# Graph attention on eight cores: other chunks of keys, a later switch to half tiles, split steps in another place

## The chip, the cores and the metric

The kernel runs on the 8 cores of one Trainium2 chip. Each core works alone on its own 1,024 of the 8,192 queries; nothing is exchanged between cores. The metric is the time of one execution in device microseconds, that of the slowest core.

## The reference

One graph attention layer with a residual and a layer norm, all in float32, with x of 8192 x 128 and an integer 0/1 matrix adj of 8192 x 8192:

```python
Wh = h @ W
s_key = Wh @ a1
s_qry = Wh @ a2
e = leaky_relu(s_qry[:, None] + s_key[None, :], negative_slope=0.2)
scores = where(adj > 0, e, -1e9)
h_prime = softmax(scores, axis=1) @ Wh
x = layernorm(x + elu(h_prime))
```

adj is 32 MB per core as int32 and x is 4 MB; both have to be read from HBM in full.

## The kernel before

The keys are cut into 64 blocks of 128 and handled in 64 **steps**. In each step one piece of adj (128 keys on the partitions by 1,024 queries, 512 KB) goes through four engines:

- **SP** issues its transfer (L264) into one of 12 buffers. From step 12 on, the issue for step i waits until the mask of step i-12 is ready. The pieces of x, four key blocks or 256 KB each, are issued on the same queue ahead of the step that stands as the last number in the table `X_PIECES`.
- **ACT** turns the integers into a mask of 0 or 2^96 (L324), and scales one block of x, with a column that holds the scale, into z (L341).
- **DVE** makes the weights: max of the query factor r and the key's own factor u, cut by the mask (L469).
- **PE** multiplies the weights with z into PSUM, eight query tiles of 128 per step (L679). A product appears as two instructions in the trace, so a step is 16 of them.

Every engine takes its instructions strictly in the order in which they are written. **Chunks**: a softmax needs a running maximum of the key scores, and it is taken once per chunk of blocks (`CHUNKS`). For each chunk DVE scores the keys (`score`, L445, four blocks each, right after the weights of the step that the table names), PE spreads the greatest scores over the partitions (`spread`, L698, after the step in `SPREAD_AFTER`), DVE makes the exponents' arguments (`exponents`, L455 to L463, after the step in `ARGS_AFTER`), and ACT the exponentials (L330 to L333, at the step before the chunk). A chunk's sums lie in one of two sets of PSUM banks, acc_a and acc_b, in turn. `merge(c)` (L494, two instructions on DVE; for chunk 0 on ACT, L371) adds a finished chunk to the rescaled sums of the earlier ones; it stands after the weights of step END[c] + MERGE_LAG - 1. GpSimd adds up x for its mean, which is off the way of the others.

**Split steps** (`HALVED`): the mask and the weights of a step are each made in two instructions of 512 queries, and PE starts the step's first four tiles when the first half is there.

**The last chunk** works on pairs (from step `FULL` on). A pair step holds two key blocks for four of the eight query tiles: the first `PAIRS` steps for tiles 0 to 3, the rest for tiles 4 to 7. So tiles 0 to 3 are complete in the middle of the last chunk. Its weights are two instructions of 512 on DVE (L477), its mask one of 1,024 on ACT; ACT scales both blocks in the first `PAIRS` steps. The last four steps are taken by PE tile by tile. Four things belong to this part:

- `X_MEAN_AFTER`: a small product on PE (L771) after the pair step of that number.
- `BASE_AFTER`: on DVE, after the weights of that step, the mean (L542) and `base` (L545), which adds it to the rescaled earlier sums.
- `sums(0)` and `sums(1)` on DVE (L559, L562): they add the last chunk's sums of tiles 0, 1 and of tiles 2, 3 to the base. They stand after the weights of step 58 (`NB - 6`), and the weights of steps 59 to 63 stand behind them. Each waits for PE to have finished its two tiles in step FULL + PAIRS - 1: step 55 before.
- `transposes` on PE (L738), after step 58; they wait for the sums.

The end of the program (a second product with W, ELU, layer norm, store) starts on DVE with L573, after PE's first tile of the last four steps.

Of the kernel before, what the change touches and what calls it, by code (L numbers as in the profile page):

```python
# [11 lines left out]
HQ = NQ // 2  # L12
T = NQ // P
NB = N // P
CHUNKS = [T, 8, 8, 12, 12, 16]
START = [sum(CHUNKS[:c]) for c in range(len(CHUNKS))]
END = [START[c] + CHUNKS[c] for c in range(len(CHUNKS))]
NC = len(CHUNKS)


X_PIECES = [(0, 0, 4, -1), (0, 4, 8, -1)]
X_PIECES += [(1, 4 * k, 4 * k + 4, (3, 4)[k]) for k in range(2)]
X_PIECES += [(2, 4 * k, 4 * k + 4, (10, 12)[k]) for k in range(2)]
X_PIECES += [(3, 4 * k, 4 * k + 4, (16, 18, 20)[k]) for k in range(3)]
X_PIECES += [(4, 4 * k, 4 * k + 4, (26, 29, 31)[k]) for k in range(3)]
X_PIECES += [(5, 4 * k, 4 * k + 4, (38, 41, 43, 44)[k]) for k in range(4)]
DOT_SLOTS = 4
MERGE_LAG = 4
ADJ_SLOTS = 12
MASK_SLOTS = 8  # L30
W_SLOTS = 14

HALVED = list(range(24))


FULL = 48
PAIRS = (NB - FULL) // 2

BY_TILE = 4
# [14 lines left out]


SCORE_AFTER = {piece[3]: [k] for k, piece in enumerate(X_PIECES) if piece[0] > 0}
ARGS_AFTER = {6: 1, 14: 2, 22: 3, 34: 4, 46: 5}

SUM_AFTER = {1: 5, 2: 7, 3: 8, 4: 11, 5: 13, 6: 17, 7: 19, 8: 21, 9: 27, 10: 30, 11: 32, 12: 39, 13: 42, 14: 45, 15: 47}
X_MEAN_AFTER = 50  # L60
BASE_AFTER = 53
MERGE_AFTER = {END[c] + MERGE_LAG - 1: c for c in range(1, NC - 1)}

SPREAD_AFTER = {4: 1, 12: 2, 20: 3, 31: 4, 44: 5}

EXP_AFTER = {START[c] - 1: c for c in range(1, NC)}
X_LESS1_AFTER = 50
# [2 lines left out]
def blocks_of(i):  # L70

    if i < FULL:
        return [i]
    first = FULL + 2 * ((i - FULL) % PAIRS)
    return [first, first + 1]


def tiles_of(i):

    if i < FULL:  # L80
        return range(T)
    half = (i - FULL) // PAIRS
    return range(half * T // 2, half * T // 2 + T // 2)


def build(nc, x, adjT, W, WTa, out):
# [4 lines left out]
    with ctx:  # L91
# [181 lines left out]
        def _(pool):  # L273
# [15 lines left out]
            def rows_of(k):  # L289
                c, lo, hi, _ = X_PIECES[k]  # L290
                return x_all[:, START[c] + lo:START[c] + hi, :]

            for k in range(1, len(X_PIECES)):
# [5 lines left out]

                pool.wait_ge(s_wts, SUM_AFTER[k] + 1)  # L300
                nc.gpsimd.tensor_tensor(x_acc[:, :, :], rows_of(0) if k == 1 else x_acc[:, :, :], rows_of(k),  # L301
# [6 lines left out]
        def _(act):  # L308
# [18 lines left out]
            def exponentials(c):  # L327
                n, cols = CHUNKS[c], slice(START[c], END[c])
                act.wait_ge(s_arg, c + 1)
                nc.scalar.activation(u[:, cols], u_arg[:, cols], ACT.Exp, scale=-SLOPE)  # L330
                if c >= 1:
                    nc.scalar.activation(f[:, c:c + 1], f_arg[:, c:c + 1], ACT.Exp)
                nc.scalar.activation(z_all[:, cols, D], b_arg[:, cols], ACT.Exp).then_inc(s_bu, 1)  # L333
# [22 lines left out]
            for i in range(1, NB):  # L356
                if i in HALVED:
                    masks(i, 0, HQ).then_inc(s_mask_half, 1)
                    masks(i, HQ, NQ).then_inc(s_mask, 1)
                else:  # L360
                    masks(i).then_inc(s_mask, 1)
                if i < FULL + PAIRS:
                    for j in blocks_of(i):
                        scaled_x(j)
                if i in EXP_AFTER:
                    exponentials(EXP_AFTER[i])
                if i == END[0] + MERGE_LAG - 1:

# [56 lines left out]
        def _(dve):  # L425
# [12 lines left out]
            def score(k):  # L438
# [3 lines left out]
                for j in range(START[c] + lo, START[c] + hi):  # L442
                    if j >= DOT_SLOTS:
# [3 lines left out]
                        op0=ALU.mult, op1=ALU.mult, accum_out=sk[:, j:j + 1]).then_inc(s_sk, 1)  # L447
                if hi == CHUNKS[c]:
                    dve.wait_ge(s_sk, END[c])
# [32 lines left out]
            def half_weights(i, half):  # L482
                if half == 1:
                    dve.wait_ge(s_mask, i + 1)
                elif i > 0:
                    dve.wait_ge(s_mask_half, HALVED.index(i))
                weights(i, half * HQ, half * HQ + HQ).then_inc((s_wts_half, s_wts)[half], 1)
# [34 lines left out]
            for i in range(NB - 5):  # L522
                if i < FULL and chunk_of(i) != chunk:
                    chunk = chunk_of(i)
                    dve.wait_ge(s_bu, chunk + 1)
                if i in HALVED:
                    if i >= 1:
# [5 lines left out]
                for k in SCORE_AFTER.get(i, []):  # L533
                    score(k)
                if i in ARGS_AFTER:
                    exponents(ARGS_AFTER[i])
                if i in MERGE_AFTER:
                    merge(MERGE_AFTER[i])
                if i == BASE_AFTER:
                    dve.wait_ge(s_xm, 1)  # L540
# [121 lines left out]
        def _(pe):  # L662
# [20 lines left out]
            def wait_for_weights(i, t):  # L683
                if i in HALVED and t == 0:
                    pe.wait_ge(s_wts_half, HALVED.index(i) + 1)
                elif t == (T // 2 if i in HALVED else tiles_of(i)[0]):
                    pe.wait_ge(s_wts, i + 1)
# [31 lines left out]
            for i in range(FULL):  # L719
# [8 lines left out]
                last.then_inc(s_used, 1)  # L728
                if i in SPREAD_AFTER:
                    spread(SPREAD_AFTER[i])  # L730

# [22 lines left out]
            for i in range(FULL, NB - BY_TILE):  # L754
# [11 lines left out]
                if i + W_SLOTS < NB:  # L766
                    last.then_inc(s_used, 1)
                if i == X_MEAN_AFTER:
                    pe.wait_ge(s_xs, 1)
# [76 lines left out]
```

## Time and profile before

| what | value |
|---|---|
| time, median of 3 runs | 146.84 us (146.82 to 148.0) |
| the profiled execution's own time | 147.58 us |
| its span, slowest core (core 5) | 145.8 us (all cores 144.7 to 145.8) |
| PE busy | 131.6 us, 90% |
| DVE busy | 122.7 us, 84% |
| ACT busy | 101.5 us, 70% |
| granted TensorE clock, mean of the cores | 0.978 to 0.993 |
| read from HBM | 37.88 MB per core |

The span is the time from the first to the last instruction of the slowest core; 1.8 us of the profiled execution lie outside it. All times below are those of core 5 and count from its span's start. Steps 0 to 63 are found in the timelines by counting: one L324 of 1,024 (or two of 512) per step on ACT, one L469 of 1,024 or two instructions of 512 on DVE, 16 of L679 on PE.

### The profile page before, as it was taken

What the parts mean: (1) busy time and instruction counts of PE and PEld (TensorE: products, weight loads), DVE (VectorE), ACT (ScalarE), POOL (GpSimd) and SP (SyncE); (2) the same over time, 40 slices, a digit from 0 to 9 for tenths busy, and PEclk for the clock granted to TensorE, in tenths of its full rate; (3) what the DMA queues carried; (4) which work ended last, traced back from release to release, by engine and by line L of the source; (5) the groups of instructions that cost most, each with busy time, mean ns of one, the idle gap of its engine ahead of it and who ended that gap; (6) DMA issues with size and microseconds to landing.
All of it is one profiled execution on the core that took longest, in us unless ns stands there. A gap on an engine that the chain in (4) does not pass through costs nothing.

```text
span 145.8 us, 3171 instructions; the slowest of 8 cores (144.7 to 145.8 us)
## 1 busy us (share of the span) xinstructions
PE 131.6 (90%) x1104; PEld 126.9 (87%) x1104; DVE 122.7 (84%) x325; ACT 101.5 (70%) x202; POOL 21.3 (15%) x26
## 2 busy tenths in 40 slices
PE   7888999999999899989999999989999899996630
PEld 7757999999999799979999999979999899995610
DVE  0579999889989999798989798799879999965582
ACT  3259687898857877955888776488999776223562
POOL 2000004521312330031230031214300000000000
PEclk9999999999999999999999999999999999999995
DMA  4899999999999999999999999999999990000112
GB/s 124 202 310 311 358 317 299 346 359 319 340 323 294 300 296 334 354 305 329 336 346 324 336 321 267 307 326 352 345 321 330 354 319 39 0 0 0 40 36 72
DMA packets 12543, 38.61 MB, mean 265 GB/s; under 512 B 1392, under 2 KB 2288, under 8 KB 12528
## 3 DMA queue, kind: packets, MB, share of 16 engines
q1 hardware_dynamic: 12384, 38.15, 81.3%
q10 hardware_dynamic: 144, 0.26, 0.5%
q8 instruction: 9, 0.15, 0.4%
q14 instruction: 6, 0.05, 0.2%
HBM read 37.88 MB, written 0.52 MB: 263 GB/s over the span
## 4 chain that ended last, share of the span: by engine, by line
DMA 23%; DVE 20%; issue 7%; ACT 7%; PE 3%; DVEq 0%; ACTq 0%
DMA adj<-adjT 23%; DVE wts L477 10%; ACT mask L324 3%; PE acc_b L679 2%; DVE wts L469 2%; ACT z_all L341 1%; DVE stats L597 1%; DVE z_all L545 1%; DVE x_all L573 1%; DVE z_all L559 1%; ACT ln_var L393 1%; DVE x_all L590 1%; PE acc_a L748 1%; ACT x_all L377 1%; DVE dot L445 1%
## 5 line engine op out<-in xcount | busy, mean ns | idle before, releaser
L324 ACT ACTIVATE mask<-adj 128x512 bf16<-128x512 int32 (+1 forms) x86 | 68.5, 823 | 21.5 <-DMA adj<-adjT 21.0
L679 PE MATMUL acc_b<-z_all,wts 128*128 128x129 f32 x576 | 67.5, 276 | 2.6 <-DVE wts L469 2.1
L469 DVE SCALAR_TENSOR_TENSOR wts<-r_ps,u,mask 128x512 f32<-128x512 f32 (+1 forms) x72 | 63.7, 922 | 7.3 <-ACT mask L324 6.6
L679 PEld LDWEIGHTS acc_b<-z_all,wts 128*128 128x128 f32 x576 | 65.6, 192 | 3.9 <-issue 3.6
L679 PE MATMUL acc_a<-z_all,wts 128*128 128x129 f32 x448 | 52.4, 276 | 1.0 <-DVE wts L469 0.5
L679 PEld LDWEIGHTS acc_a<-z_all,wts 128*128 128x128 f32 x448 | 50.9, 192 | 2.1 <-issue 1.6
L301 POOL TENSOR_TENSOR x_acc<-x_acc,x_all 128x512 f32<-128x512 f32 x14 | 17.9, 1278 | 61.5 <-DVE wts L469 61.5
L341 ACT ACTIVATE z_all<-x_all,z_all 128x128 f32<-128x128 f32 x64 | 24.1, 389 | 0.0
L477 DVE SCALAR_TENSOR_TENSOR wts<-r_ps,u,mask 128x512 f32<-128x512 f32 x32 | 21.7, 743 | 1.6 <-ACT mask L324 1.3
L445 DVE SCALAR_TENSOR_TENSOR dot<-x_all,k_key 128x128 f32<-128x128 f32 x64 | 14.7, 285 | 0.4 <-DMA x_all<-x 0.3
L387 ACT ACTIVATE x_all<-x_all 128x256 f32<-128x256 f32 (+1 forms) x5 | 1.9, 372 | 6.4 <-DVE x_all L573 5.9
L665 PEld LDWEIGHTS acc_b<-ones 128*128 128x128 f32 x26 | 4.8, 272 | 1.5 <-DVE ones L434 1.1
L665 PE MATMUL acc_b<-ones 128*128 128x128 f32 x26 | 5.1, 361 | 1.1 <-DVE ones L434 1.1
L445 DVE DVE_READ_ACCUMULATOR dot<-x_all,k_key 128x1 f32 x64 | 5.2, 82 | 0.0
L301 POOL TENSOR_TENSOR x_acc<-x_all 128x512 f32<-128x512 f32 x1 | 1.3, 1305 | 19.8 <-DVE wts L469 19.8
L573 DVE TENSOR_TENSOR x_all<-acc_a,rden 128x256 f32<-128x256 f32 x3 | 1.3, 422 | 3.4 <-PE acc_a L748 3.4
L330 ACT ACTIVATE u<-u_arg 128x8 f32<-128x8 f32 (+2 forms) x6 | 1.3, 212 | 3.7 <-DVE b_arg L463 3.6
L436 DVE COPY k_key<-acc_b 128x128 f32<-128x128 f32 x1 | 0.3, 290 | 3.9 <-PE acc_b L672 3.9
L393 ACT ACTIVATE ln_var<-mean_var,eps 128x2 f32<-128x2 f32 (+1 forms) x5 | 1.5, 291 | 2.7 <-DVE mean_var L604 2.7
L738 PE MATMUL acc_a<-ident,z_all 128*128 128x128 f32 x5 | 1.1, 295 | 2.0 <-DVE z_all L559 2.0
L748 PE MATMUL acc_a<-w_in,s_t 128*128 128x128 f32 x16 | 2.5, 281 | 0.4 <-ACT s_t L382 0.4
L494 DVE SCALAR_TENSOR_TENSOR z_all<-z_all,f,acc_b 128x774 f32<-128x774 f32 (+1 forms) x4 | 2.8, 743 | 0.0
(67 smaller groups left out, 56.4 us busy)
## 6 DMA issues: line engine op xcount, KB each, us to landing
adj<-adjT SPq DMA_DIRECT2D x64, 512.0 KB, 17.7
x_all<-x SPq DMA_DIRECT2D x15, 256.0 KB, 17.4
out<-x_all SPq DMA_DIRECT2D x3, 128.0 KB, 1.8
x_all<-x ACTq DMA_DIRECT2D x1, 256.0 KB, 3.7
out<-x_all SPq DMA_DIRECT2D x2, 64.0 KB, 2.0
wa_t<-WTa SPq DMA_DIRECT2D x1, 65.0 KB, 2.7
w_in<-W SPq DMA_DIRECT2D x1, 64.0 KB, 16.5
```

The source lines that it names most:

```text
L301: nc.gpsimd.tensor_tensor(x_acc[:, :, :], rows_of(0) if k == 1 else x_acc[:, :, :], rows_of(k), ALU.add).then_inc(s_xa, 1)
L324: return nc.scalar.activation(mask[:, i % MASK_SLOTS, lo:hi], adj[:, i % ADJ_SLOTS, lo:hi], ACT.Relu, scale=OPEN)
L341: nc.scalar.activation(z_all[:, i, 0:D], x_all[:, i, :], ACT.Copy, scale=z_all[:, i, D:E])\
L393: nc.scalar.activation(ln_var[:, lo:hi], mean_var[:, lo:hi, 1], ACT.Ln, bias=eps[:, :]).then_inc(s_ln, 1)
L445: nc.vector.scalar_tensor_tensor(out=dot[:, j % DOT_SLOTS, :], in0=x_all[:, j, :], scalar=1.0, in1=k_key[:, :], op0=ALU.mult, op1=ALU.mult ...
L469: return nc.vector.scalar_tensor_tensor(out=wts[:, i % W_SLOTS, lo:hi], in0=r[:, lo:hi], scalar=u[:, i:i + 1], in1=mask[:, i % MASK_SLOTS, ...
L477: last = nc.vector.scalar_tensor_tensor(out=wts[:, i % W_SLOTS, k * HQ:k * HQ + HQ], in0=r[:, q], scalar=u[:, j:j + 1], in1=mask[:, i % MA ...
L494: last = nc.vector.scalar_tensor_tensor(out=m, in0=m, scalar=f[:, c:c + 1], in1=sums, op0=ALU.mult, op1=ALU.add)
L573: last = nc.vector.tensor_tensor(h_scaled[:, lo:hi, :], h, rden[:, lo:hi].unsqueeze(2).to_broadcast([P, hi - lo, D]), ALU.mult)
L665: nc.tensor.matmul(warm_ps, ones[:, :], ones[:, :], start=True, stop=True)
L679: return nc.tensor.matmul(acc(c, t), lhs, z_all[:, j, :], start=j == START[c] and place(c, t)[2] == 0, stop=j == END[c] - 1, skip_group_ch ...
L748: last = nc.tensor.matmul(h_ps[n % 2][:, t - lo, :], s_t[:, t, :], w_in[:, :], start=True, stop=True)
```

## The change

Only tables and constants change, no function. Chunks become 8, 8, 12, 12, 12, 12 instead of 8, 8, 8, 12, 12, 16. With them move the places of the x pieces (none is ahead of steps 38 and 41 any more; the last three are ahead of steps 43, 46, 48 instead of 41, 43, 44), of the scores behind them, of the spreads, exponents and merges. The last chunk has 12 blocks: `FULL` goes from 48 to 52, `PAIRS` from 8 to 6, so tiles 0 to 3 are complete after step 57, not 55. `HALVED` takes in steps 44 to 51, and `MERGE_LAG` is 3.

```diff
--- before.py
+++ after.py
@@ -12,7 +12,7 @@
 HQ = NQ // 2
 T = NQ // P
 NB = N // P
-CHUNKS = [T, 8, 8, 12, 12, 16]
+CHUNKS = [T, 8, 12, 12, 12, 12]
 START = [sum(CHUNKS[:c]) for c in range(len(CHUNKS))]
 END = [START[c] + CHUNKS[c] for c in range(len(CHUNKS))]
 NC = len(CHUNKS)
@@ -20,20 +20,20 @@
 
 X_PIECES = [(0, 0, 4, -1), (0, 4, 8, -1)]
 X_PIECES += [(1, 4 * k, 4 * k + 4, (3, 4)[k]) for k in range(2)]
-X_PIECES += [(2, 4 * k, 4 * k + 4, (10, 12)[k]) for k in range(2)]
-X_PIECES += [(3, 4 * k, 4 * k + 4, (16, 18, 20)[k]) for k in range(3)]
-X_PIECES += [(4, 4 * k, 4 * k + 4, (26, 29, 31)[k]) for k in range(3)]
-X_PIECES += [(5, 4 * k, 4 * k + 4, (38, 41, 43, 44)[k]) for k in range(4)]
+X_PIECES += [(2, 4 * k, 4 * k + 4, (9, 11, 12)[k]) for k in range(3)]
+X_PIECES += [(3, 4 * k, 4 * k + 4, (20, 22, 24)[k]) for k in range(3)]
+X_PIECES += [(4, 4 * k, 4 * k + 4, (32, 34, 36)[k]) for k in range(3)]
+X_PIECES += [(5, 4 * k, 4 * k + 4, (43, 46, 48)[k]) for k in range(3)]
 DOT_SLOTS = 4
-MERGE_LAG = 4
+MERGE_LAG = 3
 ADJ_SLOTS = 12
 MASK_SLOTS = 8
 W_SLOTS = 14
 
-HALVED = list(range(24))
-
-
-FULL = 48
+HALVED = list(range(24)) + list(range(44, 52))
+
+
+FULL = 52
 PAIRS = (NB - FULL) // 2
 
 BY_TILE = 4
@@ -54,14 +54,14 @@
 
 
 SCORE_AFTER = {piece[3]: [k] for k, piece in enumerate(X_PIECES) if piece[0] > 0}
-ARGS_AFTER = {6: 1, 14: 2, 22: 3, 34: 4, 46: 5}
-
-SUM_AFTER = {1: 5, 2: 7, 3: 8, 4: 11, 5: 13, 6: 17, 7: 19, 8: 21, 9: 27, 10: 30, 11: 32, 12: 39, 13: 42, 14: 45, 15: 47}
-X_MEAN_AFTER = 50
-BASE_AFTER = 53
+ARGS_AFTER = {6: 1, 14: 2, 26: 3, 38: 4, 50: 5}
+
+SUM_AFTER = {1: 5, 2: 7, 3: 8, 4: 10, 5: 13, 6: 15, 7: 21, 8: 23, 9: 27, 10: 33, 11: 35, 12: 39, 13: 44, 14: 47, 15: 51}
+X_MEAN_AFTER = 54
+BASE_AFTER = 57
 MERGE_AFTER = {END[c] + MERGE_LAG - 1: c for c in range(1, NC - 1)}
 
-SPREAD_AFTER = {4: 1, 12: 2, 20: 3, 31: 4, 44: 5}
+SPREAD_AFTER = {4: 1, 12: 2, 24: 3, 36: 4, 48: 5}
 
 EXP_AFTER = {START[c] - 1: c for c in range(1, NC)}
 X_LESS1_AFTER = 50
```

The first place is the end of DVE's list. Before, from the weights of step 47 on (L477 with x8 are steps 48 to 51; L559 and L562 are sums(0) and sums(1)):

```order
L469 SCALAR_TENSOR_TENSOR wts<-r_ps,u,mask 128x1024
L477 SCALAR_TENSOR_TENSOR wts<-r_ps,u,mask 128x512 x8
L494 SCALAR_TENSOR_TENSOR z_all<-z_all,f,acc_b 128x774
L494 SCALAR_TENSOR_TENSOR z_all<-z_all,f,acc_b 128x258
L477 SCALAR_TENSOR_TENSOR wts<-r_ps,u,mask 128x512 x4
L542 TENSOR_SCALAR x_mean<-acc_a 128x128
L545 SCALAR_TENSOR_TENSOR z_all<-z_all,f,x_mean 128x1032
L477 SCALAR_TENSOR_TENSOR wts<-r_ps,u,mask 128x512 x10
L559 TENSOR_TENSOR z_all<-z_all,acc_a 128x258
```

And with the change, from the weights of step 51 on (L477 with x6 are steps 52 to 54):

```order
L469 SCALAR_TENSOR_TENSOR wts<-r_ps,u,mask 128x512 x2
L477 SCALAR_TENSOR_TENSOR wts<-r_ps,u,mask 128x512 x6
L494 SCALAR_TENSOR_TENSOR z_all<-z_all,f,acc_b 128x774
L494 SCALAR_TENSOR_TENSOR z_all<-z_all,f,acc_b 128x258
L477 SCALAR_TENSOR_TENSOR wts<-r_ps,u,mask 128x512 x6
L542 TENSOR_SCALAR x_mean<-acc_a 128x128
L545 SCALAR_TENSOR_TENSOR z_all<-z_all,f,x_mean 128x1032
L477 SCALAR_TENSOR_TENSOR wts<-r_ps,u,mask 128x512 x2
L559 TENSOR_TENSOR z_all<-z_all,acc_a 128x258
```

The last merge moves from behind step 51 to behind step 54, mean and base from behind step 53 to behind step 57. The sums stay behind step 58, so one step of weights is between base and sums instead of five.

The second place is the end of SP's list; each L264 is one step's adj. Before, from step 31 on, after the x piece that goes ahead of it:

```order
L264 DMA adj<-adjT 128x1024
L259 DMA w_in<-W 128x128
L264 DMA adj<-adjT 128x1024 x6
L251 DMA x_all<-x 128x512
L264 DMA adj<-adjT 128x1024 x3
L251 DMA x_all<-x 128x512
L264 DMA adj<-adjT 128x1024 x2
L251 DMA x_all<-x 128x512
L264 DMA adj<-adjT 128x1024
L251 DMA x_all<-x 128x512
L264 DMA adj<-adjT 128x1024 x20
```

With the change, from step 32 on:

```order
L264 DMA adj<-adjT 128x1024 x2
L251 DMA x_all<-x 128x512
L264 DMA adj<-adjT 128x1024 x2
L251 DMA x_all<-x 128x512
L264 DMA adj<-adjT 128x1024 x7
L251 DMA x_all<-x 128x512
L264 DMA adj<-adjT 128x1024 x3
L251 DMA x_all<-x 128x512
L264 DMA adj<-adjT 128x1024 x2
L251 DMA x_all<-x 128x512
L264 DMA adj<-adjT 128x1024 x16
```

Ahead of step 44's adj there are now two x pieces fewer, ahead of step 31's also two fewer, ahead of steps 12 to 15 and of step 36 one more; from step 48 on the number is the same.

## Rows read from the trace of the kernel before

**Rows 1.** Windows: stretch, length, busy per engine (instructions), PE clock, DMA share, GB/s.

```profile
100.00:113.50 13.50, 13.50 (x121) 13.33 (x120) 11.86 (x18) 13.50 (x27) 2.46 (x3) 1.00 1.00 332
...
109.20:127.90 18.70, 18.10 (x158) 17.59 (x157) 18.47 (x31) 12.97 (x19) 0.00 (x0) 1.00 0.60 205
128.60:145.80 17.20, 8.55 (x69) 7.60 (x67) 10.14 (x42) 7.19 (x24) 0.00 (x0) 0.88 0.10 31
```

**Rows 2.** Timeline, PE, steps 20 and 28: start, us, instruction, count, [idle before <-releaser].

```profile
49.44 2.02 PE L679 MATMUL acc_b<-z_all,wts 128*128 128x129 f32 x16 [0.62 <-DVE wts L469]
...
65.37 7.63 PE L679 MATMUL acc_a<-z_all,wts 128*128 128x129 f32 x64 [0.49 <-DVE wts L469]
```

**Rows 3.** Timeline, PE, 95 to 129 us; 16 instructions are one step.

```profile
95.50 2.02 PE L679 MATMUL acc_b<-z_all,wts 128*128 128x129 f32 x16 [0.57 <-DVE wts L469]
...
115.05 3.81 PE L679 MATMUL acc_a<-z_all,wts 128*128 128x129 f32 x32 [0.48 <-DVE wts L477]
118.70 5.52 PE L679 MATMUL acc_b<-z_all,wts 128*128 128x129 f32 x48
124.06 0.38 PE L738 MATMUL acc_a<-ident,z_all 128*128 128x128 f32 x2
...
127.95 0.68 PE L679 MATMUL acc_b<-z_all,wts 128*128 128x129 f32 x4 [0.17 <-DVE wts L477]
```

**Rows 4.** Timeline, DVE, 98 to 130 us; two L477 instructions are one step.

```profile
106.57 1.41 DVE L477 SCALAR_TENSOR_TENSOR wts<-r_ps,u,mask 128x512 f32<-128x512 f32 x2 [1.07 <-ACT mask L324]
107.89 1.40 DVE L494 SCALAR_TENSOR_TENSOR z_all<-z_all,f,acc_b 128x774 f32<-128x774 f32 x2
109.22 2.72 DVE L477 SCALAR_TENSOR_TENSOR wts<-r_ps,u,mask 128x512 f32<-128x512 f32 x4
111.85 0.28 DVE L542 TENSOR_SCALAR x_mean<-acc_a 128x128 f32<-128x128 f32 x1
...
113.50 6.68 DVE L477 SCALAR_TENSOR_TENSOR wts<-r_ps,u,mask 128x512 f32<-128x512 f32 x10
120.09 0.41 DVE L559 TENSOR_TENSOR z_all<-z_all,acc_a 128x258 f32<-128x258 f32 x1
...
121.14 6.67 DVE L477 SCALAR_TENSOR_TENSOR wts<-r_ps,u,mask 128x512 f32<-128x512 f32 x10
129.12 0.42 DVE L573 TENSOR_TENSOR x_all<-acc_a,rden 128x256 f32<-128x256 f32 x1 [1.31 <-PE acc_a L748]
```

**Rows 5.** Timeline, ACT, 84 to 130 us; one mask is one step.

```profile
92.98 1.06 ACT L324 ACTIVATE mask<-adj 128x1024 bf16<-128x1024 int32 x1 [1.70 <-DMA adj<-adjT]
...
99.62 0.22 ACT L330 ACTIVATE u<-u_arg 128x16 f32<-128x16 f32 x1 [0.46 <-DVE b_arg L463]
...
99.94 1.04 ACT L324 ACTIVATE mask<-adj 128x1024 bf16<-128x1024 int32 x1
...
104.55 1.04 ACT L377 ACTIVATE x_all<-x_all 128x1024 f32<-128x1024 f32 x1
105.49 1.04 ACT L324 ACTIVATE mask<-adj 128x1024 bf16<-128x1024 int32 x1
106.44 0.68 ACT L341 ACTIVATE z_all<-x_all,z_all 128x128 f32<-128x128 f32 x2
107.03 1.04 ACT L324 ACTIVATE mask<-adj 128x1024 bf16<-128x1024 int32 x1
...
123.13 1.06 ACT L324 ACTIVATE mask<-adj 128x1024 bf16<-128x1024 int32 x1 [0.23 <-DMA adj<-adjT]
```

**Rows 6.** Lines by form: shape, count, busy us, mean ns, idle before, releaser.

```profile
L324 ACT ACTIVATE mask<-adj 128x1024 bf16<-128x1024 int32 x40 | 42.0, 1053 | 14.2 <-DMA adj<-adjT 14.0
L469 DVE SCALAR_TENSOR_TENSOR wts<-r_ps,u,mask 128x512 f32<-128x512 f32 x48 | 33.3, 744 | 2.2 <-ACT mask L324 2.1
L469 DVE SCALAR_TENSOR_TENSOR wts<-r_ps,u,mask 128x1024 f32<-128x1024 f32 x24 | 30.4, 1279 | 5.1 <-ACT mask L324 4.5 <-issue 0.5
L324 ACT ACTIVATE mask<-adj 128x512 bf16<-128x512 int32 x46 | 26.4, 622 | 7.2 <-DMA adj<-adjT 6.9
```

## Prediction

> **What bounds the kernel now.** I read the windows first, then PE's and DVE's timelines, then ACT's. From 109.2 to 127.9 us both PE (18.10 of 18.70 us) and DVE (18.47) are busy; from 128.6 to the end each is busy for little more than half of the 17.2 us [rows 1]. So the kernel is a long stretch paced by PE and, at its end, by DVE, and then a chain of small steps that passes from PE to DVE to ACT. What starts the chain is the last pair of weights: DVE makes ten instructions without a gap from 121.14 to 127.8, PE waits 0.17 us for the last of them at 127.95, and DVE waits for PE until 129.12 [rows 3, 4]. That is the place where a gain has to arrive. The mask of the last step starts at 123.13, when its adj has landed [rows 5], and is ready about 1.1 us later, 124.2; its weights end only at 127.8, so transfers don't set the end, DVE's list does.
>
> DVE has no gap in that list from 106.57 on [rows 4]. PE has gaps: 0.62 us at step 20, 0.49 at step 28, 0.57 at step 44, 0.48 at step 54 [rows 2, 3]. Apart from these it goes at (124.06 - 118.70) / 3 = 1.79 us a step [rows 3].
>
> One distance decides this change. Step 55 completes tiles 0 to 3; PE ended it when step 56 began, at 118.70 [rows 3], and DVE came to sums(0) at 120.09 [rows 4]: the sums found their input 1.4 us old. With the change they need step 57. Before, step 57 ended at 118.70 + 2 x 1.79 = 122.27, which is 2.2 us after DVE comes to the sums.
>
> **The change, part by part.** The sum is made on the profiled execution (147.58 us, span 145.8); the difference is then put on the median, 146.84, which is 0.5% lower.
>
> *Place of the x pieces.* A piece is half of an adj step, 256 KB; at 332 GB/s [rows 1] it is worth 0.79 us of the queue. Step 44's mask waited 1.70 us for its adj [rows 5], and behind it came PE's 0.57 us [rows 3]. Two pieces fewer ahead of it bring it up to 1.6 us earlier, so I take this stall as gone. Steps 12 to 15 get theirs 0.79 us later, and two scorings stand closer together there; a stall of up to 0.8 us is possible. It comes before the 0.62 us at step 20, which stood behind a merge and a scoring that now lie elsewhere; a late PE has less to wait for there. I set the two against each other and count zero; their bounds are +0.17 (0.79 - 0.62) and -0.62.
>
> *Place of merges, mean and base.* The 0.49 us at step 28 followed a merge right ahead of that step's weights; merge 2 now follows step 30. The 0.48 us at step 54 followed mean and base (111.85 to 113.50) ahead of step 54's weights; they move behind step 57, where PE still has step 57 to do. I take both as gone, 0.97 us. But the moved merges now stand beside other full steps (30, 42). Nothing shows what that costs; the nearest row is the same thing at step 28, 0.49 us, and the bounds are 0 and 2 x 0.49. I charge 0.5. So PE gains 0.57 + 0.97 - 0.50 = 1.04 us and ends step 57 at 121.23. Bounds: nothing gained, 122.27; every gap gone, the one at step 20 too, 2.16 us, 120.11.
>
> *Split steps 44 to 51.* DVE: 2 x 744 - 1279 = 0.21 us more per step [rows 6], 0.84 us for steps 44 to 47; steps 48 to 51 were two instructions already. ACT: 2 x 622 - 1053 = 0.19 us for each of eight steps, 1.5 us. I cost both at nothing where the masks wait for adj, as at step 44: full steps on DVE waited 4.5 us for masks in all, and whole masks 14.0 us for adj [rows 6]. With that cover gone, the price is 0.84 us on DVE. In exchange PE gets the first half about 0.5 us earlier (744 against 1279), which is part of why I count the stall at 44 as gone.
> The Trainium skill speaks against the split ("VectorE: DVE Perf Modes", section "The TRN2 errata"): each instruction that reads SBUF pays a fixed extra, about 150 cycles at 0.96 GHz, so few large ones are better. By that, my estimate from its figure is 4 x 0.16 = 0.6 us more DVE work; the rows' 0.84 us is what I used, and the sum is the same by either as long as the cover holds.
>
> *DVE from step 52 to the sums.* ACT's path to mask 52: before, 7.09 us from mask 48 (99.94) to mask 52 (107.03) [rows 5]. Now four splits add 0.76, four scalings fewer take off 4 x 0.295 = 1.18 (two took 107.03 - 106.44), and the exponentials that stood ahead of mask 48 (99.62 to 99.94) are in between, 0.32: -0.10, so mask 52 starts at 106.9. A mask's start to its weights' start is 106.57 - 105.49 = 1.08 us: the weights of step 52 at 108.0. Masks follow at 1.54 us (105.49 to 107.03), and weights take 6.59 / 5 = 1.32 a step, so DVE is held to the masks: step 54 starts at 111.1 and ends at 112.4. The merge takes 1.33 (107.89 to 109.22): 113.7. Three steps: 117.7. Mean and base, 1.65: 119.3. Step 58: 120.65 [rows 4, 5]. That is 0.56 us later than before, since the merge no longer fills the time in which DVE waits for masks.
>
> *The sums.* They take (121.14 - 120.09) / 2 = 0.53 us each. PE finishes tiles 0 and 1 four instructions, 0.45 us, ahead of the step's end, at 120.8, so sums(0) goes from 120.8 to 121.3 and sums(1), whose tiles are ready at 121.23, to 121.85. Before they were done at 121.14: **0.7 us later**. Behind them are the ten instructions of steps 59 to 63, which PE needs; with 6.67 us they end at 128.5 instead of 127.8. PE gets through step 58 (123.0), transposes (0.43 us) and step 59 sooner than that, so it waits for the last weights as before. From the last weights to the end is 18.0 us, in which nothing changes. Sum: +0.7 us, a span of 146.5, and against the median **147.5 us**.
>
> **Rivals.**
>
> *PE is as late as before (slower).* The stalls at 28, 44 and 54 go, but others take their place: in the full steps 24 to 43 a merge or a scoring lies next to each x piece, and PE is ahead of nothing there. Then step 57 ends at 122.27, DVE stands idle ahead of sums(0), and the sums are done at 122.80: +1.66 us, 148.5 us. With the early 0.17 us it is 148.7. It passes one per cent (below) once step 57 ends after 121.14 + 1.47 - 0.53 = 122.08, that is when PE gains less than 0.2 us. For it: each gap of PE ended on DVE's weights, and DVE's work grows. Against: two of the three gaps have a named cause that is moved away. 22 in 100.
>
> *PE gains more than I charge, and DVE's masks come sooner.* All gaps gone: step 57 ends at 120.11, and the sums can't be done before 120.11 + 0.53 = 120.64, which is -0.5 us: 146.3 us. DVE alone, with its 120.65 for step 58, ends the sums at 121.70, +0.56. Between them lie -0.5 to +0.2, for which mask 52 must start up to a microsecond earlier. For it: adj may land well ahead of masks 48 to 51, whose starts show no wait. Against: ACT was busy all of 100 to 113.5 [rows 1]. 20 in 100, centre 146.7.
>
> *The gaps of PE come off the end.* The removed 0.49 + 0.57 + 0.48 = 1.54 us arrive in full: 145.3 us. Against it: DVE is busy 18.47 of 18.70 us and has the last word [rows 1]. 4 in 100.
> The Trainium skill ("Perfetto Trace Analysis", section "Optimization Strategies") would have it so: keep matmul utilization high, and when PE waits, speed up who it waits for. Here the same engine that PE waited for early is the one that ends late, and the change makes it wait for PE.
>
> **How the numbers follow.** My forecast, between +0.2 and +1.3 us, has 52 in 100; the three rivals 22, 20 and 4; 2 are left. The predicted time is 147.5. The range is the lower bound of the second rival to the upper one of the first, 146.3 to 148.7; outside are the third and what is left. One per cent is 1.47 us, about what a measurement can tell: the limits are 145.4 and 148.3. Slower than that needs most of the first rival (its own span is +1.2 to +1.8): 17 in 100. Faster needs the third: 5. Within: 78.
>
> **What would show it.** Right: PE without waits at steps 28, 44 and 54; DVE with idle time of some tenths ahead of sums(0), released by PE, where it had none; the weights of step 63 ending near 128.5 and 18.0 us from there to the end. The first rival would show 1 us or more of idle time there, and new waits of PE between steps 24 and 43. The second would show no idle time there and sums done before 121.3. I am wrong in kind if the last weights no longer set the start of the chain, or if a transfer does: a mask of steps 59 to 63 later than 124.

## The result and the profile after

The changed kernel takes 147.37 us (median of 20 runs, 146.72 to 148.39), the kernel before, in the same rounds, 146.73 us (20 runs). The ratio is 1.0041 [1.0024, 1.0058], so the change costs about 0.6 us. The forecast was 147.5 us, no change beyond one per cent, and a small loss. The time came out as forecast; its parts did not, and this section shows which. Left out of every ratio and mean below are the runs that lie more than 1.5% above the fastest of their kernel or in which one die is longer at a lower clock: one of the changed kernel's second series (147.1 us in its slowest core) and two of the six with wider waits.

The page of the changed kernel's profiled execution (147.41 us, span 145.6 us), parts 1 and 2: busy time, share, instructions of each engine, and the granted clock in 40 slices of the span.

```profile
PE 132.5 (91%) x1104; PEld 128.2 (88%) x1104; DVE 123.0 (84%) x329; ACT 101.5 (70%) x210; POOL 21.3 (15%) x26
...
PEclk9999999999999999999999999999999999959998
```

The shares are those of before to a point. One digit is new to the reader: a 5 in the 36th slice, at about 127 to 131 us, just behind the last weights. Core 1, the slowest, is the one whose page this is. Its PE timeline from step 24 on (start, us, instruction, count, [idle before <-releaser]):

```profile
57.10 2.02 PE L679 MATMUL acc_b<-z_all,wts 128*128 128x129 f32 x16 [0.81 <-DVE wts L469]
...
86.46 16.25 PE L679 MATMUL acc_b<-z_all,wts 128*128 128x129 f32 x144
...
108.30 5.60 PE L679 MATMUL acc_a<-z_all,wts 128*128 128x129 f32 x48
113.73 0.39 PE L771 MATMUL acc_a<-x_sum,over_n 128*128 128x128 f32 x2
114.00 5.60 PE L679 MATMUL acc_a<-z_all,wts 128*128 128x129 f32 x48
119.61 2.02 PE L679 MATMUL acc_b<-z_all,wts 128*128 128x129 f32 x16
...
124.62 0.68 PE L679 MATMUL acc_b<-z_all,wts 128*128 128x129 f32 x4 [0.16 <-DVE wts L477]
125.93 0.68 PE L679 MATMUL acc_b<-z_all,wts 128*128 128x129 f32 x4 [0.63 <-DVE wts L477]
127.25 0.99 PE L679 MATMUL acc_b<-z_all,wts 128*128 128x129 f32 x4 [0.63 <-DVE wts L477]
128.03 1.91 PE L748 MATMUL acc_a<-w_in,s_t 128*128 128x128 f32 x8
129.74 3.85 PE L679 MATMUL acc_b<-z_all,wts 128*128 128x129 f32 x28
```

Steps 40 to 48 are one run of 144 instructions without a gap: the 0.57 us of step 44 [rows 3] are gone, and so are those of steps 28 (it begins at 64.80 without a wait) and 54 [rows 2, 3]. Step 24 has a new wait. Steps 61, 62 and 63 each wait for their weights, 0.16, 0.63 and 0.63 us, where before only step 63 waited, 0.17 us [rows 3]. Then come rows that are longer than their work: the eight instructions of L748, the projection, take 1.91 us. In core 5 of the same execution, after the same three waits, they take 1.05:

```profile
126.54 0.68 PE L679 MATMUL acc_b<-z_all,wts 128*128 128x129 f32 x4 [0.63 <-DVE wts L477]
127.06 1.05 PE L748 MATMUL acc_a<-w_in,s_t 128*128 128x128 f32 x8
127.95 3.29 PE L679 MATMUL acc_b<-z_all,wts 128*128 128x129 f32 x28
```

The windows of both cores say why (stretch, length, busy time of PE, PEld, DVE, ACT, POOL, then the granted clock, DMA share and GB/s). Core 1:

```profile
122.00:127.00 5.00, 3.82 (x29) 3.30 (x28) 5.00 (x8) 0.89 (x3) 0.00 (x0) 1.00 0.00 0
127.00:129.00 2.00, 1.75 (x9) 1.78 (x10) 0.10 (x1) 0.00 (x0) 0.00 (x0) 0.62 0.00 0
129.00:131.00 2.00, 2.00 (x12) 2.00 (x12) 1.80 (x5) 0.83 (x2) 0.00 (x0) 0.53 0.00 0
```

Core 5:

```profile
122.00:127.00 5.00, 3.57 (x28) 3.08 (x27) 4.39 (x7) 0.69 (x3) 0.00 (x0) 1.00 0.00 0
127.00:129.00 2.00, 2.00 (x20) 2.00 (x20) 1.23 (x4) 0.46 (x2) 0.00 (x0) 1.00 0.00 0
129.00:131.00 2.00, 2.00 (x21) 2.00 (x19) 2.00 (x11) 0.37 (x1) 0.00 (x0) 1.00 0.00 0
```

In core 1 the clock falls to its lower level (0.5 of full speed, 1.2 instead of 2.4 GHz) for some 3 us, exactly where the chain of small steps begins. DVE, which opens that chain with L573, feels it. DVE's timeline in core 1:

```profile
120.43 6.67 DVE L477 SCALAR_TENSOR_TENSOR wts<-r_ps,u,mask 128x512 f32<-128x512 f32 x10
129.13 0.42 DVE L573 TENSOR_TENSOR x_all<-acc_a,rden 128x256 f32<-128x256 f32 x1 [2.03 <-PE acc_a L748]
```

And in core 5:

```profile
118.67 0.41 DVE L559 TENSOR_TENSOR z_all<-z_all,acc_a 128x258 f32<-128x258 f32 x1
...
119.72 6.67 DVE L477 SCALAR_TENSOR_TENSOR wts<-r_ps,u,mask 128x512 f32<-128x512 f32 x10
127.70 0.42 DVE L573 TENSOR_TENSOR x_all<-acc_a,rden 128x256 f32<-128x256 f32 x1 [1.31 <-PE acc_a L748]
```

L573 waits 2.03 us for PE in core 1, and 1.31 in core 5, as it did before [rows 4]. The difference, 0.7 us, belongs to this core alone; but the metric is the slowest of eight. No part of the prediction spoke of the clock.

Sums(0) at 118.67 in core 5 found its input ready; it waited for PE in only one of the eight cores (core 2, 0.45 us).

### The profile page after: what moved, and what is told of

It reads as the page before. It is cut to its first block and busy times, and to the rows that moved or that the text cites. A ratio compares the mean times of both kernels' runs of the same rounds, so it can differ in the third digit from the quotient of the medians.

```text
span 145.6 us, 3191 instructions; the slowest of 8 cores (144.1 to 145.6 us)
## 1 busy us (share of the span) xinstructions
PE 132.5 (91%) x1104; PEld 128.2 (88%) x1104; DVE 123.0 (84%) x329; ACT 101.5 (70%) x210; POOL 21.3 (15%) x26
## 5 line engine op out<-in xcount | busy, mean ns | idle before, releaser
L469 DVE SCALAR_TENSOR_TENSOR wts<-r_ps,u,mask 128x512 f32<-128x512 f32 (+1 forms) x84 | 69.4, 871 | 7.2 <-ACT mask L324 6.3
L679 PE MATMUL acc_b<-z_all,wts 128*128 128x129 f32 x608 | 72.0, 278 | 3.4 <-DVE wts L469 2.0
L679 PEld LDWEIGHTS acc_b<-z_all,wts 128*128 128x128 f32 x608 | 70.0, 194 | 4.8 <-issue 4.7
L679 PE MATMUL acc_a<-z_all,wts 128*128 128x129 f32 x416 | 48.2, 276 | 0.3
L679 PEld LDWEIGHTS acc_a<-z_all,wts 128*128 128x128 f32 x416 | 47.1, 192 | 1.0 <-issue 0.8
L477 DVE SCALAR_TENSOR_TENSOR wts<-r_ps,u,mask 128x512 f32<-128x512 f32 x24 | 16.3, 743 | 0.9 <-ACT mask L324 0.7
L573 DVE TENSOR_TENSOR x_all<-acc_a,rden 128x256 f32<-128x256 f32 x3 | 1.3, 425 | 4.1 <-PE acc_a L748 4.1
L748 PE MATMUL acc_a<-w_in,s_t 128*128 128x128 f32 x16 | 3.4, 354 | 0.4 <-ACT s_t L382 0.4
L748 PEld LDWEIGHTS acc_a<-w_in,s_t 128*128 128x128 f32 x16 | 3.0, 262 | 0.6 <-ACT s_t L382 0.6
L330 ACT ACTIVATE u<-u_arg 128x12 f32<-128x12 f32 (+1 forms) x6 | 1.2, 206 | 3.1 <-DVE b_arg L463 3.1
```

Source lines behind the costliest of these rows:

```text
L469: return nc.vector.scalar_tensor_tensor(out=wts[:, i % W_SLOTS, lo:hi], in0=r[:, lo:hi], scalar=u[:, i:i + 1], in1=mask[:, i % MASK_SLOTS, ...
L477: last = nc.vector.scalar_tensor_tensor(out=wts[:, i % W_SLOTS, k * HQ:k * HQ + HQ], in0=r[:, q], scalar=u[:, j:j + 1], in1=mask[:, i % MA ...
L573: last = nc.vector.tensor_tensor(h_scaled[:, lo:hi, :], h, rden[:, lo:hi].unsqueeze(2).to_broadcast([P, hi - lo, D]), ALU.mult)
L679: return nc.tensor.matmul(acc(c, t), lhs, z_all[:, j, :], start=j == START[c] and place(c, t)[2] == 0, stop=j == END[c] - 1, skip_group_ch ...
L748: last = nc.tensor.matmul(h_ps[n % 2][:, t - lo, :], s_t[:, t, :], w_in[:, :], start=True, stop=True)
```

## The experiments

Two explanations were put against each other first. **The list**: the order of DVE's work puts its last weights later, as the prediction has it. **The clock**: PE, now ahead, waits before the last steps, and the clock falls behind these waits in some cores. All ratios are against the kernel before, run in the same rounds.

**Filling PE's waits** (after, with two products of ones ahead of the waits for steps 62 and 63).

```diff
             def products_of(t, lo, hi):
                 for i in range(NB - BY_TILE + lo // 2, NB - BY_TILE + hi // 2):
                     pe.wait_ge(s_z, NB)
+                    if t == LAST_TILES[0] and i >= NB - 2:
+                        pe.wait_ge(s_st, 2)
+                        for _ in range(2):
+                            nc.tensor.matmul(acc_a[:, 2, 2 * P:3 * P], ones[:, :], ones[:, :], start=True, stop=True)
                     wait_for_weights(i, T // 2)
```

> The changed kernel with two products of ones, about 0.44 us, put on PE ahead of the wait for the weights of step 62 and again of step 63, into a bank nobody reads; in the profile PE waited 0.63 us at each. Theory A (in some cores these waits make the granted clock fall to half, as in core 1 of the changed kernel, which lost 0.85 us in the projections and 0.56 us in the products behind; the slowest of eight cores sets the time): no core has a clock under 1.00 from 124 to 134 us, and the time falls by 0.4 to 0.9 us against the changed kernel, to a ratio of 0.998 to 1.001 with the kernel before. Theory B (the time rose because the last weights end later, the clock is no matter): same as the changed kernel, ratio 1.004 within 0.001.

Measured: 146.99 us, ratio 1.0020 [1.0001, 1.0039]. PE in its slowest core, 6:

```profile
125.56 0.61 PE L782 MATMUL acc_a<-ones 128*128 128x128 f32 x4
...
126.81 0.61 PE L782 MATMUL acc_a<-ones 128*128 128x128 f32 x4
127.58 0.71 PE L679 MATMUL acc_b<-z_all,wts 128*128 128x129 f32 x4 [0.16 <-DVE wts L477]
128.13 1.06 PE L748 MATMUL acc_a<-w_in,s_t 128*128 128x128 f32 x8
```

With useless work on PE the kernel is faster, by less than the 0.4 to 0.9 us expected, and between the last weights and 135 us no core of this profile shows the lower clock. The gain is near the resolution, so both kernels were run once more, side by side.

> The changed kernel, unchanged, on the same chip and in the same rounds as the three others of this call, for the comparison with the filled one: ratio 1.003 to 1.005 with the kernel before; cores whose granted clock is half somewhere between 126 and 134 us: 0 to 2 of 8.

> The filled kernel again (two products of ones ahead of the last two weights' products). Work is added and none taken away, so whatever it gains against the changed kernel of the same rounds is the clock's. Theory A: 0.2 to 0.5 us less than the changed kernel, and no core at half clock between 126 and 134 us. Theory B: the same as the changed kernel or slower.

Measured: the changed kernel again 1.0036 [1.0004, 1.0068], with filler 1.0013 [0.9994, 1.0033]. In the profile of the first, cores 0 and 5 fell to the lower clock; PE and a window of core 0:

```profile
126.71 1.08 PE L679 MATMUL acc_b<-z_all,wts 128*128 128x129 f32 x4 [0.63 <-DVE wts L477]
127.58 1.92 PE L748 MATMUL acc_a<-w_in,s_t 128*128 128x128 f32 x8
```

```profile
127.00:129.00 2.00, 2.00 (x11) 2.00 (x11) 0.32 (x1) 0.00 (x0) 0.00 (x0) 0.50 0.00 0
```

Not every late core is one whose clock fell. The slowest core of this profile, core 1 (146.2 us), keeps the full clock and takes 17.7 us from its last weights to the end. One of its masks waited 2.89 us for adj, another 1.86; PE then waited ahead of steps 32 and 36, and the sums for PE. ACT, PE and DVE of core 1:

```profile
69.69 1.06 ACT L324 ACTIVATE mask<-adj 128x1024 bf16<-128x1024 int32 x1 [2.89 <-DMA adj<-adjT]
...
72.21 7.64 PE L679 MATMUL acc_a<-z_all,wts 128*128 128x129 f32 x64 [0.45 <-DVE wts L469]
80.70 2.02 PE L679 MATMUL acc_a<-z_all,wts 128*128 128x129 f32 x16 [0.85 <-DVE wts L469]
...
120.77 0.42 DVE L559 TENSOR_TENSOR z_all<-z_all,acc_a 128x258 f32<-128x258 f32 x1 [0.55 <-PE acc_a L679]
...
129.82 0.42 DVE L573 TENSOR_TENSOR x_all<-acc_a,rden 128x256 f32<-128x256 f32 x1 [1.31 <-PE acc_a L748]
```

The spans of all cores in all these runs (us; in brackets 95% intervals of the differences, from resampling the runs) separate the two effects. Before was run in three sets of rounds, with means of 144.43 to 144.45; the cores of before in the rounds of the changed kernel's first series are not on record.

| kernel | runs | mean of all cores | mean of the slowest core | cores over 0.55 above their run's median |
|---|---|---|---|---|
| before (three sets of rounds) | 69 | 144.44 | 145.00 | 6% |
| after, both series | 31 | 144.81 | 145.58 | 13% |
| after with filler, both series | 24 | 144.65 | 145.18 | 4% |

The slowest core lost 0.58 us [0.40, 0.75]. Filler gives back 0.40 [0.18, 0.62] of it and leaves 0.18 [0.01, 0.35]. In the rounds that before, after and filler shared (the second series), the loss is 0.56 [0.20, 0.90] and filler gives back 0.43 [0.06, 0.79]. The mean of all cores gains 0.16 [0.05, 0.26] by the filler, the median core of a run 0.06 [-0.05, 0.17]; 0.06 is a shorter wait of L573 behind the last weights, 1.25 instead of 1.31 us in every core at the full clock. So the filler mainly takes away late cores, not time in every core.

**Wider waits** (after, with an idle DVE instruction of 512 ahead of the weights of steps 62 and 63), to see whether longer waits bring the lower clock to more cores.

```diff
             def late_weights(i):
+                if i >= NB - 2:
+                    nc.vector.scalar_tensor_tensor(out=pad[:, i % 2, :], in0=r[:, HQ:NQ], scalar=u[:, 0:1],
+                                                   in1=mask[:, (i - 1) % MASK_SLOTS, 0:HQ], op0=ALU.max, op1=ALU.min)
                 dve.wait_ge(s_mask, i + 1)
```

> The changed kernel with an idle instruction of 0.67 us on DVE ahead of the weights of steps 62 and 63: PE's two waits of 0.63 us become about 1.3 us each, and the last weights end 1.33 us later. Theory A (waits ahead of the last weights bring the clock down): several cores at half clock behind the last weights, each of them 0.7 us later than the others, so the slowest core rises by 1.7 to 2.1 us against the changed kernel. Theory B: by 1.33 us, ratio 1.013 with the kernel before.

Measured: 1.0191 [1.0148, 1.0234], from four runs. Mean of all cores +1.85, of the slowest +2.2 us against the changed kernel in the same rounds; the two instructions alone are 1.3. Six of eight cores fell to the lower clock. PE in core 4, which fell:

```profile
129.02 1.20 PE L683 MATMUL acc_b<-z_all,wts 128*128 128x129 f32 x4 [1.29 <-DVE wts L478]
130.01 1.91 PE L752 MATMUL acc_a<-w_in,s_t 128*128 128x128 f32 x8
```

And in core 0, which didn't:

```profile
128.53 0.68 PE L683 MATMUL acc_b<-z_all,wts 128*128 128x129 f32 x4 [1.29 <-DVE wts L478]
129.05 1.06 PE L752 MATMUL acc_a<-w_in,s_t 128*128 128x128 f32 x8
```

In the two profiles of the changed kernel, with waits of 0.63 and 0.63, 3 of 16 cores were at the lower clock; with 1.29 and 1.29, 6 of 8; with the waits filled, none of 16. Two more profiles with these waits, those of the whole steps and of the later x_less1 below, show 1 of 16. Four of 32 against none of 16 would prove little. But every run's result has the mean granted clock of each core, and a mean of 0.976 or less occurs only with these waits, or wider ones, unfilled (the lowest anywhere else is 0.977):

| kernel | cores at 0.976 or less |
|---|---|
| after, both series | 23 of 248 |
| after with whole steps or a later x_less1 | 16 of 192 |
| after with wider waits | 10 of 32 |
| after with filler | 0 of 192 |
| before | 0 of 552 |
| before with the same idle work | 0 of 48 |
| projections inside the waits, all four kernels | 0 of 240 |

These counts are lower bounds: core 1 above fell and has a mean of 0.985. The 23 cores lie 0.54 us above their run's median on average, the other 225 at 0.04, and in 11 of the 31 runs the slowest core is one of the 23. Together with the share of late cores in the first table (13% against 4%) that ties the fall of the clock to the waits, and some of the late cores to the fall. Why one core falls and its neighbour with the same waits doesn't, no run here shows.

**The same idle work in the kernel before**, whose PE has only one wait there:

```diff
             def late_weights(i):
+                if i >= NB - 2:
+                    nc.vector.scalar_tensor_tensor(out=pad[:, i % 2, :], in0=r[:, HQ:NQ], scalar=u[:, 0:1],
...
```

> The kernel before with an idle instruction of the weights' kind (512 queries, 0.67 us each) on DVE ahead of the weights of steps 62 and 63, result unused: PE gets about 1.3 us of waits right ahead of its last weights, as it has in the changed kernel (1.4). The last weights end 1.33 us later. Theory A (such waits make the clock fall in some cores, and the slowest of eight shows it): the cores' mean rises by 1.5 to 1.8 us, the mean of the slowest by 1.6 to 2.1, ratio 1.011 to 1.014, with half clock between 126 and 134 us in some core if the profile catches one. Theory B (the clock plays no part): mean and slowest both rise by 1.33, ratio 1.009.

Measured: 1.0105 [1.0066, 1.0144], slowest core +1.54 us, mean of all cores +1.40. PE and a window of core 0:

```profile
128.16 0.68 PE L683 MATMUL acc_b<-z_all,wts 128*128 128x129 f32 x4 [1.29 <-DVE wts L478]
128.68 1.06 PE L752 MATMUL acc_a<-w_in,s_t 128*128 128x128 f32 x8
```

```profile
129.00:131.00 2.00, 2.00 (x20) 2.00 (x19) 1.60 (x5) 0.83 (x2) 0.00 (x0) 1.00 0.00 0
```

No core of this profile fell, and none of the 48 cores of the six runs has a low mean clock: the cost is little more than the work put in, 1.3 us. So one wait of 1.29 us did not do here what three of 0.16, 0.63 and 0.63 did in after. The 0.1 to 0.2 us beyond the work stay unexplained.

**Projecting inside the waits.** The projections of the first tile's two halves, which are useful work, go ahead of the last steps' products.

```diff
-            products_of(first, 0, 8)
+            products_of(first, 0, 4)
             project(0)
+            products_of(first, 4, 6)
             project(1)
+            products_of(first, 6, 8)
```

> The changed kernel with project(0) moved ahead of step 62's product of the first tile and project(1) ahead of step 63's, so that PE does them while it waits for weights, and DVE needn't wait for them behind its last weights (it waited 2.03 us in core 1, 1.3 us in the others). If the chain of small steps starts where DVE's weights end, units 0 and 1 go 1.3 us or more earlier on DVE, and since PE's next products end about 1.3 us ahead of what DVE wanted from them, 1.0 to 1.9 us come off the end: ratio 0.991 to 0.997 with the kernel before. If PE's products behind the first tile set the end: no gain, ratio 1.002 to 1.005.

> The same move of the two projections in the kernel before the change. There PE waited only 0.17 us for the last weights, so the projections, 0.9 us, delay the first tile's last product by 0.7 us, but DVE's wait of 1.31 us behind its last weights goes. If DVE's list sets the end, 0.5 to 1.3 us come off: ratio 0.991 to 0.997. If PE does: 0.0 to 0.7 us later, ratio 1.000 to 1.005.

Measured: in the changed kernel 145.52 us, 0.9923 [0.9901, 0.9944]; in the kernel before 145.44 us, 0.9913 [0.9894, 0.9932]. Core 3 of the changed kernel, PE, then DVE:

```profile
125.14 0.61 PE L748 MATMUL acc_a<-w_in,s_t 128*128 128x128 f32 x4
...
126.45 0.61 PE L748 MATMUL acc_a<-w_in,s_t 128*128 128x128 f32 x4
```

```profile
120.43 6.67 DVE L477 SCALAR_TENSOR_TENSOR wts<-r_ps,u,mask 128x512 f32<-128x512 f32 x10
127.02 0.41 DVE L573 TENSOR_TENSOR x_all<-acc_a,rden 128x256 f32<-128x256 f32 x1
```

L573 now follows the last weights without a wait; the 1.31 us of before [rows 4] are gone in both kernels. PE's waits are down to 0.16 and 0.19 us in this core, and no core of the two profiles falls there. What the change costs is then 0.05 us on the slowest core [-0.22, 0.32] and 0.16 on the mean of all [0.00, 0.36]: the same small rest that the filler left.

**Steps 44 to 51 whole again** (after, with the table of before for `HALVED`).

```diff
-HALVED = list(range(24)) + list(range(44, 52))
+HALVED = list(range(24))
```

> The changed kernel without the split of steps 44 to 51 (whole masks and weights there, as before). If the split is what lets PE run without stalls from step 44 on, PE's stall at step 44 comes back (0.3 to 0.6 us) and the transposes come later by as much; the time is the changed kernel's or up to 0.5 us more. If the place of the x pieces did it, PE shows no stall there and DVE, with 0.84 us less work, is no later: ratio 1.001 to 1.005.

Measured: 1.0033 [1.0015, 1.0052] against 1.0041 for the changed kernel. The slowest core is at 145.46 us on average, against 145.58. PE's steps 40 to 48 in core 1:

```profile
86.10 16.47 PE L679 MATMUL acc_b<-z_all,wts 128*128 128x129 f32 x144
```

No wait came back at step 44, in any of the eight cores, although the whole masks did. So the place of the x pieces removed it, and the split is worth nothing either way. The page shows its work, DVE 122.3 us busy instead of 123.0, but not its time: the masks' waits cover it, as the prediction had it.

**The kernel before once more**, for a second profile.

> The kernel before, unchanged, for a second profile. The first one is an execution of 147.58 us, 0.85 us above the median of its runs. If it was only drawn from the late end, the last weights end near 126.4 us here (126.0 to 127.2 in the cores of the kernel before with moved projections, whose list is the same up to there), not 127.7, and the spans lie between 143.9 and 145.0; all waits keep their places and sizes. If the first profile is typical, spans are 144.7 to 145.8 again.

Measured: 146.17 us, spans of 143.8 to 144.4. DVE in core 4:

```profile
105.14 1.41 DVE L477 SCALAR_TENSOR_TENSOR wts<-r_ps,u,mask 128x512 f32<-128x512 f32 x2 [1.07 <-ACT mask L324]
...
118.67 0.41 DVE L559 TENSOR_TENSOR z_all<-z_all,acc_a 128x258 f32<-128x258 f32 x1
```

DVE's waits stand where they stood [rows 4] and have the same lengths; PE's at step 54 is there in all cores, that at step 44 in four (0.21 to 0.50 us). But all lies earlier: core 5, whose rows stand ahead of the prediction, begins its sums at 118.86 here and at 120.09 there. Over the cores the last weights end at 126.32 us on average here, 127.35 in the first profile of before, 126.75 in that of after. The structure repeats from one execution to the next; the place in time does not, to about a microsecond. Two profiles can't measure a term of 0.5 us; the series of runs above can.

**A later x_less1.** ACT's 1.04 us for x_less1 [rows 5] stand ahead of the masks that DVE waits for; they are moved behind step 59.

```diff
-X_LESS1_AFTER = 50
+X_LESS1_AFTER = 59
```

> The changed kernel with ACT's x - 1 of own rows (1.04 us) moved from behind step 50 to behind step 59, where ACT waits for adj anyway. Masks 51 to 57 come up to 1 us earlier, DVE loses its wait of 0.2 to 0.65 us at step 52. Theory A (the forecast's: DVE meets PE's step 57 at the sums, both about equally late): DVE shows 0.3 to 0.8 us of wait for PE ahead of the sums in nearly all cores, and of the half microsecond only 0 to 0.2 us reach the end: ratio 1.002 to 1.004 with the kernel before. Theory B (DVE's own list alone sets the end): no wait at the sums, 0.4 to 0.6 us off the end, ratio 1.000 to 1.001.

Measured: 1.0030 [1.0011, 1.0048] against 1.0041, no difference to be told. Sums(0) waited for PE in two of eight cores (0.27 and 0.58 us), where nearly all were expected to wait if PE's step 57 held them. Core 4 shows another owner of the time, first ACT, then DVE:

```profile
105.97 1.06 ACT L324 ACTIVATE mask<-adj 128x1024 bf16<-128x1024 int32 x1 [1.13 <-DMA adj<-adjT]
```

```profile
107.06 4.47 DVE L477 SCALAR_TENSOR_TENSOR wts<-r_ps,u,mask 128x512 f32<-128x512 f32 x6 [1.36 <-ACT mask L324]
```

With ACT free earlier, step 52's mask waits for adj. That fits a DVE list that ACT, the transfers and PE hold at nearly the same time, so that freeing one shows the next; this one profile doesn't show it for every core.

**Combinations.** The moved projection and the later x_less1, in the kernel before, and in the changed kernel (there with steps 24 to 27 split as well, against the new wait at step 24).

```diff
-X_LESS1_AFTER = 50
+X_LESS1_AFTER = 59
...
-            products_of(first, 0, 8)
+            products_of(first, 0, 4)
...
```

and, in the changed kernel alone:

```diff
-HALVED = list(range(24)) + list(range(44, 52))
+HALVED = list(range(28)) + list(range(44, 52))
```

> The kernel before with the two projections moved into PE's products of the first late tile (as in the run that gave 0.9913) and ACT's x - 1 moved behind step 59, which takes away DVE's wait of 1.07 us for mask 51. There the sums find step 55 done 1.4 us earlier, so nothing holds DVE: its last weights end 0.9 to 1.1 us earlier. PE can follow by the 0.48 us of its stall at step 54 alone. So 0.4 to 0.9 us off that run, ratio 0.985 to 0.989. If PE is what sets the end there already: 0 to 0.2 us, ratio 0.990 to 0.992.

> The changed kernel with the projections in PE's waits (ratio 0.9923 alone), x - 1 moved behind step 59, and steps 24 to 27 split as well, where PE had a new stall of 0.45 to 1.85 us. If PE's step 57 and the landing of adj hold DVE at the sums, little is left to gain: 0 to 0.4 us off, ratio 0.990 to 0.993, so that the kernel before with the first two edits (0.9871) stays ahead. If the stall at step 24 is what made PE late at step 57, the sums come 0.4 to 0.8 us earlier, ratio 0.986 to 0.990.

Measured: in the kernel before 144.91 us, 0.9871 [0.9841, 0.9901]; in the changed kernel 145.54 us, 0.9925 [0.9900, 0.9951]. DVE of the former in core 4:

```profile
99.83 6.00 DVE L477 SCALAR_TENSOR_TENSOR wts<-r_ps,u,mask 128x512 f32<-128x512 f32 x8 [0.24 <-ACT mask L324]
105.75 1.40 DVE L494 SCALAR_TENSOR_TENSOR z_all<-z_all,f,acc_b 128x774 f32<-128x774 f32 x2
...
119.00 6.67 DVE L477 SCALAR_TENSOR_TENSOR wts<-r_ps,u,mask 128x512 f32<-128x512 f32 x10
125.76 0.42 DVE L573 TENSOR_TENSOR x_all<-acc_a,rden 128x256 f32<-128x256 f32 x1
```

In the kernel before, the later x_less1 takes away the 1.07 us ahead of step 51 [rows 4], and 0.5 us of them arrive (145.44 to 144.91). In the changed kernel it brings nothing over the projection alone (145.52 to 145.54): the wait at step 24 is gone, but sums(0) begins at 118.4 to 119.1 against 117.3 to 118.4, and in three cores it waits 0.19 to 0.37 us for PE to end step 57. Here the changed order costs 0.6 us by the medians, 0.8 [0.4, 1.2] by the means of the slowest cores. That fits the forecast's mechanism, a later meeting of sums and PE; the waits are smaller than that, so it isn't shown to be all of it. The version built on the kernel before is the fastest of all and beats both kernels by 1.8 and 2.5 us.

## Why the prediction was right, and where it wasn't

**The sum.** Forecast +0.7 us, measured +0.6. The forecast put 0.56 of it on DVE's list and 0.15 on the list's wait for step 57. The runs put about 0.2 there (filler leaves 0.18; with the projection moved, 0.05 on the slowest core and 0.16 on the mean) and 0.3 to 0.4 on late cores that filling PE's waits takes away. Filler only adds work, so apart from the 0.06 us of L573's shorter wait I put these to the clock; core by core that is shown for a third of the late ones (11 of 33 have a mean clock of 0.976 or less). The total is right partly by luck: one term was too large, and one was missing.

**DVE's list.** The forecast was 12.65 us from the weights of step 52 to sums(0) (108.0 to 120.65); in core 5 of after they are 12.64 (106.03 to 118.67). That arithmetic held. The term mis-sized is the start of step 52's weights: forecast 1.43 us behind those of step 51 in the kernel before. Four profiles share before's list up to the sums (the two of before, moved projections, idle work); there step 51's weights start at 105.07 to 106.11 on average over the cores, 105.5 in the middle. In both profiles of after step 52's start at 106.3, 0.8 later. The sums begin at 118.60 to 119.63 in the four, 119.04 in the middle, and at 119.02 and 119.15 in after: hardly later, and the runs make it 0.2.

**The sums meet step 57.** The forecast had 0.15 us of waiting in every core. It happened, of 0.41 to 0.55 us, in 3 of 16 cores of the two profiles of after; elsewhere DVE came just behind PE. The place was right. The size of PE's gain was not: 1.04 us forecast, 1.5 measured against the second profile of before (step 58 begins at 119.25 on average in after, at 120.77 there), 1.9 against the middle of the four, 121.2. Part of the difference stood in no wait of the rows: before, in core 1 of the second profile, the 48 instructions of steps 51 to 53 and the wait behind them last from 107.43 to 113.72, 6.29 us for 3 x 1.79 = 5.4 of work, and only 0.48 of the rest is listed as idle.

**PE's stalls.** Those at steps 28, 44 and 54 went, as forecast. The charge of 0.5 for waits elsewhere has its place: step 24, 0.81 us in core 1, which by step 28 has cost nothing against the second profile of before (both begin it at 64.80 in core 1). That the x places and not the split took the wait at step 44 away was right in its main reason; the half step's share of it, put down as "part of why", was not needed. The price put on the split was too high too: 0.21 us of DVE a step came from two mean durations, but two halves overlap (1.41 us for a pair [rows 4], not 2 x 0.744), and in the same core the eight splits add 0.7 to 0.8 us of busy time, 0.1 a step.

**From the last weights to the end.** 18.0 us forecast. In the seven cores of after with the full clock it is 17.7 to 18.1, and in core 1 145.6 - 127.10 = 18.5. This is the failed step: "in which nothing changes". It holds the program's order, and not the clock that PE brings along. The forecast itself had PE through steps 58 and 59 "sooner than that, so it waits for the last weights as before"; the wait was not as before. Three waits stood where one had, and I costed waits off the critical path at nothing.
The Trainium skill ("TensorE: Matmul & The Clock Gate", section "A second HAM failure mode: psum-queue depth-cycling") tells of PE that idles briefly but often between groups of matmuls, and so goes back and forth between the two clock levels. The traces agree that short waits are enough: none of the three was longer than 0.63 us.

**The rivals.** PE as late as before: not in general, it gained more than charged; but core 1 of the second profile of after shows this rival's signs, new waits at steps 32 and 36 and 0.55 us ahead of the sums, and set that execution's time. PE gains more: yes, by half a microsecond or more, but the early PE was of no use, since DVE's own list ended the sums. The gaps' 1.54 us coming off the end: no. The loss that did come, through a PE that is too early, was no rival.

## What to carry to other kernels

A wait that "costs nothing" because another engine has the last word may still cost: look at the granted clock of the stretch behind it, core by core, and put work that is needed anyway into it. (Here two small projections: 1.3 us, more than the change was worth in either direction; that gain is DVE's own wait for them, which went in both kernels, and not the clock's.) Where the time is that of the slowest of eight cores, an event in one core of eight costs far more than an eighth of its price: here 0.7 us in the core that it meets, and 0.3 to 0.4 in the time. And compare a distance of half a microsecond between two kernels over many runs, not between two profiles, whose places in time differ by more than that.

## What the runs showed of the hardware

- PE's granted clock fell from 1.00 to 0.50 right behind three waits of 0.16, 0.63 and 0.63 us with work between them; in that state the eight projections took 1.91 instead of 1.05 us and the next 28 instructions 3.85 instead of 3.29. It happened in 3 of the 16 cores of the two profiles of after; with waits of 0.16, 1.29 and 1.29 in 6 of 8; with the waits filled in none of 16, and a mean clock of 0.976 or less stood in 23 of 248 cores of after and in none of 552 of before.
- Which cores fall changes from run to run, with nothing in the program to tell them apart: core 1 in one profile, cores 0 and 5 in the next.
- Eight split masks and weights added 0.7 us of busy time to DVE (122.3 to 123.0) and no time that could be measured. Two halves of 512 overlap: 0.74 us each, 1.41 for the pair.
- The granted clock also fell to 0.50 in every core of every profile at some point between 136 and 145 us, in the last small steps; what that costs was not tried.
